# One attention and gated MLP layer on one core: rounded weights turned by DMA transposes, second chunk's keys turned later, squares ahead of a normalisation, last output projection one tile later

## The diff under test

- The 48 transposes of the rounded weights on TensorE, and their three copies on VectorE, are replaced by six transposing DMAs on SP's queue, issued in pass 2 of the last chunk. The layout of wguT changes to match, and the up half is multiplied by hscale in place.
- In the second chunk the four query blocks are turned together at step 11, and the keys one step after the chunk began; the splits on ScalarE and VectorE take the queries first there, and the score step that first reads the new keys waits for their copy.
- ScalarE squares and copies qkv blocks 2 and 3 before it normalises rows of blocks 4 and 5.
- The 12 transposes of WARM[2] are left out.
- O_TILE goes from 4 to 5 and DLAG from 5 to 6.

```diff
-WARM = [36, 24, 12]
+WARM = [36, 24]
...
-TURN_IN_0 = {10: 1, 11: 2}
+
+UNITS = [[0, 1, 2, 3, 4], [1, 2, 3, 4, 0]]
+NT = len(UNITS[0])
+TURN_IN_0 = {11: 4}
...
             plan.append(("T", 1, left_1.pop(0)))
         if n == last0:
 
-            plan += [("V", n - 1), ("V", n)] + [("T", 1, k) for k in left_1]
+            plan += [("V", n - 1), ("V", n)]
+        if c == 1 and n == first[c] + 1:
+            plan.append(("T", 1, left_1.pop(0)))
...
         if c == NCH - 1 and n == first[c] + 51:
             plan.append(("M", 0))
-        if c == NCH - 1 and n in (first[c] + 53, first[c] + 55, first[c] + 57):
-            plan.append(("W", (n - first[c] - 53) // 2))
...
-        wguT = wT[:, 0:2 * 2 * F].rearrange("p (a h) -> p a h", a=2)
+
+        wguT = wT[:, 0:2 * 2 * F]
...
-        DLAG = 5
-        O_TILE = 4
+        DLAG = 6
+        O_TILE = 5
...
+                    if (c, i) == (NCH - 1, 2):
+
+                        sp.wait_ge(w_quant, NPIECE)
+                        sp.wait_ge(v_ready, NCH)
+                        for m in (2, 3, 0, 1):
+                            cols = slice(F * m, F * (m + 1))
+                            sp.dma_start_transpose(wguT[:, cols].rearrange("p (k t) -> p k t", t=128),
+                                                   wq[:, cols]).then_inc(up_turned if m >= 2 else w_turned, 16)
+                        for dt in range(2):
+                            sp.dma_start_transpose(wpT[:, :, 128 * dt:128 * (dt + 1)],
+                                                   wq[:, F * (4 + dt):F * (5 + dt)]).then_inc(w_turned, 16)
...
                 act.wait_ge(rotated, c + 1)
                 if c:
                     act.wait_ge(turned, NT * c)
+                if c:
+                    nc.scalar.copy(qslot(0, BPC, 1), heads(ra)[:, :, 0:HEADS]).then_inc(high_ready, 1)
                 for j in range(2):
                     ins = nc.scalar.copy(krows(j, 2), heads(ra)[:, :, HEADS:QKH])
                 ins.then_inc(high_ready, 1)
-                nc.scalar.copy(qslot(0, BPC, 1), heads(ra)[:, :, 0:HEADS]).then_inc(high_ready, 1)
+                if c == 0:
+                    nc.scalar.copy(qslot(0, BPC, 1), heads(ra)[:, :, 0:HEADS]).then_inc(high_ready, 1)
...
                     if b < 2 * BPC:
                         square(b, src)
                     qkv_rows(b, src)
-                if pb < 2:
+                if pb == 1:
                     normal_pair()
-                    if pb:
-                        normal_pair()
+                    normal_pair()
...
                 if c < 2:
 
+
                     keys = heads(ra)[:, :, HEADS:QKH]
-                    for j in range(2):
-                        ins = nc.vector.tensor_copy(krows(j, 0), keys)
-                    link(ins)
-                    for j in range(2):
-                        ins = nc.vector.tensor_tensor(krows(j, 1), keys, krows(j, 0), ALU.subtract)
-                    ins.then_inc(stack_ready, 1)
+
+                    def split_keys():
+                        for j in range(2):
+                            ins = nc.vector.tensor_copy(krows(j, 0), keys)
+                        link(ins)
+                        for j in range(2):
+                            ins = nc.vector.tensor_tensor(krows(j, 1), keys, krows(j, 0), ALU.subtract)
+                        ins.then_inc(stack_ready, 1)
+
+                    if c == 0:
+                        split_keys()
                     link(nc.vector.tensor_copy(qslot(0, BPC, 0), heads(ra)[:, :, 0:HEADS]))
                     for n in range(BPC):
                         nc.vector.tensor_tensor(qslot(n, n + 1, 2), heads(ra)[:, n:n + 1, 0:HEADS], qslot(n, n + 1, 0),
                                                 ALU.subtract).then_inc(stack_ready, 1)
+                    if c:
+                        split_keys()
                     return
...
-                    elif e[0] == "W":
-                        u = e[1]
-                        dve.wait_ge(w_turned, u + 1)
-                        src = pair16(SLOT[e])
-                        if u == 0:
-                            ins = nc.vector.tensor_copy(wguT[:, :, 0:F], src.rearrange("p (a h) -> p a h", a=2))
-                        elif u == 1:
-                            ins = nc.vector.tensor_scalar(wguT[:, :, F:2 * F], src.rearrange("p (a h) -> p a h", a=2),
-                                                          hscale[:, 0:1], None, ALU.mult)
-                        else:
-                            ins = nc.vector.tensor_copy(wpT[:, :, :], src.rearrange("p (h c) -> p h c", c=C))
-                        ins.then_inc(w_turned_out, 1)
+
+                        dve.wait_ge(up_turned, 2 * 16)
+                        up = wguT[:, 2 * F:4 * F]
+                        nc.vector.tensor_scalar(up, up, hscale[:, 0:1], None, ALU.mult).then_inc(w_turned_out, 1)
...
                         keep_warm(WARM[1])
                 pe.wait_ge(xh_ready, PAIRS)
                 pe.wait_ge(qkv_ready, FIRST_Q)
-                keep_warm(WARM[2])
...
                     if kind == "T":
                         _, c, k = e
-                        pe.wait_ge(stack_ready, NT * c + k + 1)
-                        pe.wait_ge(high_ready, 2 * c + (2 if k else 1))
+                        pe.wait_ge(stack_ready, NT * c + UNITS[c].index(k) + 1)
+                        pe.wait_ge(high_ready, 2 * c + (1 if (k == 0) == (c == 0) else 2))
                         turn(c, k, pairh(SLOT[e])).then_inc(turned, 1)
...
                             u = ("S", n, min(p, UNITS_OF[n] - 1))
                             if p < UNITS_OF[n] and FREED[u]:
                                 pe.wait_ge(*FREED[u])
+                            if (c, i, kind, p) == (1, 0, "a", 0):
+                                pe.wait_ge(turned_out, 2 * NT - len(BY_ACT))
...
-                    elif kind == "W":
-                        u = e[1]
-                        pe.wait_ge(w_quant, NPIECE)
-                        dst = pair16(SLOT[e])
-                        for k in range(16):
-                            if u < 2:
-                                a, r = divmod(k, 8)
-                                col = (8 * u + r) * C + 128 * a
-                            else:
-                                ht, dt = divmod(k, 2)
-                                col = 2 * F // 128 * C + dt * F + 128 * ht
-                            ins = nc.tensor.transpose(dst[:, 128 * k:128 * (k + 1)], wq[:, col:col + 128], identb[:, :])
-                        ins.then_inc(w_turned, 1)
...
                 pe.wait_ge(probs_ready, UBASE[NSTEP])
-                pe.wait_ge(w_turned_out, 3)
+                pe.wait_ge(w_turned_out, 1)
+                pe.wait_ge(w_turned, 4 * 16)
...
-                                ins = mm(pp[:, 2 * (n % 2) + half, :], wguT[:, a, F * half + 128 * ht:F * half + 128 * (ht + 1)],
+                                ins = mm(pp[:, 2 * (n % 2) + half, :], wguT[:, 128 * (2 * (F // 128 * half + ht) + a):128 * (2 * (F // 128 * half + ht) + a + 1)],
...
                         gate_up(n)
                     if n == O_TILE:
                         out_projection(NCH - 1, pair(2), range(BPC))
-                    if n == NCH * NHT + DLAG - 3:
+                    if n == NCH * NHT + 2:
```

More of the change, by code:

```diff
@@ L43 @@
 ACT_NORMAL = (2, 3, 4, 5, 6, 7)
-UNITS = [0, 1, 2, 3, 4]
-NT = len(UNITS)
-TURN_IN_0 = {10: 1, 11: 2}
+UNITS = [[0, 1, 2, 3, 4], [1, 2, 3, 4, 0]]
+NT = len(UNITS[0])
+TURN_IN_0 = {11: 4}
 PAIRS = NBLK // 2
@@ L60, in attention_plan @@
     steps = [(c, i, kind) for c in range(NCH) for i in range(RATIO) for kind in list(range(BPC * c)) + ["a", "b", "c"]]
-    plan = [("T", 0, k) for k in UNITS] + [("Q", FIRST_Q), ("R", 0)]
+    plan = [("T", 0, k) for k in UNITS[0]] + [("Q", FIRST_Q), ("R", 0)]
     last0 = 3 * RATIO - 1
-    left_1 = list(UNITS)
+    left_1 = list(UNITS[1])
     first = {}
@@ L249, in layer_kernel @@
         w_quant = sem("w_quant")
-        w_turned, w_turned_out = sem("w_turned"), sem("w_turned_out")
+        up_turned, w_turned, w_turned_out = sem("up_turned"), sem("w_turned"), sem("w_turned_out")
         rm_scores, rm_done = sem("rm_scores"), sem("rm_done")
@@ L275, in layer_kernel @@
         users = []
-        t_no = o_no = w_no = 0
-        BY_ACT = [("T", 0, UNITS[j]) for j in (1, 3)]
+        t_no = o_no = 0
+        BY_ACT = [("T", 0, UNITS[0][j]) for j in (1, 3)]
         for e in plan:
@@ L295, in layer_kernel @@
                 users.append((e, (maxima_out, 1)))
-            elif e[0] == "W":
-                w_no += 1
-                users.append((e, (w_turned_out, w_no)))
         SLOT = {u: k % 3 for k, (u, _) in enumerate(users)}
@@ L616, in _ @@
                 if e in BY_ACT:
-                    act.wait_ge(turned, NT * e[1] + UNITS.index(e[2]) + 1)
+                    act.wait_ge(turned, NT * e[1] + UNITS[e[1]].index(e[2]) + 1)
```

(25 more changed lines are left out.)

## The computation

```python
# x: (1, 2048, 256) f32; 16 query heads, 4 key/value groups, head size 16
xn = layernorm(x)
q, k, v = xn @ Wq + bq, xn @ Wk + bk, xn @ Wv + bv
q_r = rope(q / (norm(q) + 1e-6) * alpha * 4)
k_r = rope(k / (norm(k) + 1e-6))
y = softmax(where(causal, q_r @ k_r.T / 4, -inf)) @ v
attn = y @ Wo + bo

def ternary_quant(w):                      # groups of 64 weights, bf16
    scale = clip(mean(abs(w_g)), 1e-8)
    return clip(round(w_g / scale), -1, 1) * scale

gate, up = split(xn @ ternary_quant(w_gate_up).T)   # w_gate_up: (2048, 256)
h = silu(gate) * up
out = x + attn + rms_norm(h) @ ternary_quant(w_proj).T   # w_proj: (256, 1024)
```

## Baseline

| | value |
| --- | --- |
| time, median of 3 runs | 420.38 us (420.23 to 421.18) |
| profiled execution, its own time | 419.13 us |
| its span in the profile | 417.4 us |
| TensorE matmul (PE) busy | 377.6 us, 90% |
| ScalarE (ACT) busy | 334.2 us, 80% |
| VectorE (DVE) busy | 277.4 us, 66% |
| GpSimd (POOL) busy | 138.5 us, 33% |
| chain that ended last | PE 38%, ACT 33%, issue 13%, DVE 9% |
| mean granted TensorE clock | 0.998 of full speed |

### One profiled run, no edit

The page is one execution under the profiler, slowest core; times in us unless marked ns, Lnnn a source line. Parts: engine busy times, 40 slices in busy tenths (PEclk is TensorE's granted clock), DMA queues, the critical chain, the costliest instruction groups (busy, mean ns, idle before and its releaser), DMA issues.

```text
span 417.4 us, 7494 instructions
## 1 busy us (share of the span) xinstructions
PE 377.6 (90%) x2866; PEld 151.6 (36%) x2866; DVE 277.4 (66%) x582; ACT 334.2 (80%) x428; POOL 138.5 (33%) x194
## 2 busy tenths in 40 slices
PE   5888877999999998989999899899899799999995
PEld 5566224223222321211222211212133466666664
DVE  5789998996234079994032999995423956666764
ACT  2486895997899889999998999999997466656570
POOL 5830475242220223041400702402003354555450
PEclk9999999999999999999999999999999999999999
DMA  7500011000460001138000102110000000101011
GB/s 171 158 2 0 3 52 52 1 2 0 102 127 26 2 0 39 39 82 147 0 27 2 50 27 75 40 63 2 27 2 25 0 2 2 52 2 51 2 51 55
DMA packets 27947, 16.26 MB, mean 39 GB/s; under 512 B 18561, under 2 KB 25348, under 8 KB 27908
## 3 DMA queue, kind: packets, MB, share of 16 engines
q1 hardware_dynamic: 27456, 15.47, 14.2%
q10 hardware_dynamic: 452, 0.28, 0.2%
HBM read 6.30 MB, written 2.10 MB: 20 GB/s over the span
## 4 chain that ended last, share of the span: by engine, by line
PE 38%; ACT 33%; issue 13%; DVE 9%; POOL 3%; SPq 2%; DMA 1%; ACTq 0%; DVEq 0%
ACT probs L633 32%; PE pp L1302 12%; PE pp L1245 8%; PE pp L1310 6%; PE pp L1224 5%; POOL probs L510 3%; PE pp L1155 3%; PE pp L1095 2%; DMA x<-in_L_attn_x_dram 1%; SPq L383 1%; DVE yden L875 1%; PE pp L1283 1%; PE pp L1265 1%; DVE stacks L1055 1%; PE pp L1123 0%
## 5 line engine op out<-in xcount | busy, mean ns | idle before, releaser
L633 ACT ACTIVATE probs<-pp 128x1024 f32<-128x1024 f32 x272 | 252.4, 1134 | 16.6 <-PE pp L1224 16.5
L1245 PE MATMUL pp<-probs,vst 128*32 128x512 f32 (+3 forms) x1280 | 146.3, 539 | 8.6 <-POOL probs L510 8.5
L510 POOL TENSOR_SCALAR_AFFINE_SELECT probs<-probs 128x256 f32<-128x256 f32 (+1 forms) x112 | 56.5, 522 | 217.3 <-ACT probs L633 215.4
L1224 PE MATMUL pp<-stacks 64*128 64x512 f16 (+3 forms) x640 | 97.7, 351 | 13.9 <-ACT probs L633 4.8
L1224 PEld LDWEIGHTS pp<-stacks 64*128 64x128 f16 x640 | 24.6, 93 | 135.5 <-ACT probs L633 114.1
L539 POOL TENSOR_TENSOR probs<-probs 128x512 f32<-128x512 f32 x27 | 40.9, 1513 | 37.2 <-ACT probs L656 37.2
L1302 PE MATMUL pp<-xh,qkv 128*128 128x512 f16 x128 | 48.5, 379 | 0.0
L1302 PE MATMUL pp<-xl,qkv 128*128 128x512 f16 x128 | 48.5, 379 | 0.0
L1245 PEld LDWEIGHTS pp<-probs,vst 128*32 128x32 f32 x1280 | 27.0, 108 | 54.8 <-issue 37.9
L647 ACT ACTIVATE probs<-pp 128x512 f32<-128x512 f32 x32 | 19.1, 597 | 33.7 <-PE pp L1302 33.5
L1050 DVE TENSOR_TENSOR probs<-probs,pp 128x512 f32<-128x512 f32 x32 | 21.9, 685 | 20.3 <-ACT probs L647 17.4
(11 more groups left out here) (154 smaller groups left out, 372.9 us busy)
## 6 DMA issues: line engine op xcount, KB each, us to landing
x<-in_L_attn_x_dram SPq DMA_DIRECT2D x4, 512.0 KB, 5.1
w<-in_L_ffn_w_gate_up_dram SPq DMA_DIRECT2D x8, 256.0 KB, 2.7
ynum<-yraw SPq DMA_DIRECT2D x16, 128.0 KB, 2.7
yden<-yraw SPq DMA_DIRECT2D x16, 128.0 KB, 2.9
out_dram<-x SPq DMA_DIRECT2D x3, 512.0 KB, 3.0
w<-in_L_ffn_w_proj_dram SPq DMA_DIRECT2D x4, 256.0 KB, 2.7
wqkv<-in_L_attn_Wq_dram SPq DMA_DIRECT2D x1, 256.0 KB, 4.3
wo<-in_L_attn_Wo_dram SPq DMA_DIRECT2D x1, 256.0 KB, 5.4
```

The costliest lines, as they stand in the source:

```text
L510: nc.gpsimd.affine_select(out=d, in_=d, compare_op=ALU.is_ge, fill=0.0, base=0, pattern=[[0, d.shape[1]], [1, BLK]], channel_multiplier=-1 ...
L633: nc.scalar.activation(probs_v[:, n % PRING, 2 * p:2 * p + 2, :], pair(SLOT[("S", n, p)])[:, :, :], ACT.Exp, scale=exp_scale).then_inc(pro ...
L1224: ins = mm(pair(SLOT[u])[:, j, col:col + CH - q0], kst[rows, i, BLK * s:BLK * (s + 1)], qst[rows, c % 2, RATIO // 2 * i + p, q0:CH], start ...
L1245: ins = mm(acc(i)[32 * r:32 * r + 32, q0:CH], vst[:, s, i, :], probs_v[:, n % PRING, bank, col:col + CH - q0], start=s == 0, stop=n == LAS ...
```

## On the chip

Run time went up by 0.59%.

| | before | changed |
| --- | --- | --- |
| median of executions | 420.23 us (7 runs, 419.07 to 421.18) | 422.27 us (7 runs, 421.57 to 424.52) |
| span in the profile | 417.4 us | 421.3 us |
| mean granted TensorE clock in it | 0.998 | 0.996 |

The ratio is 1.0059 with a 95% interval of 1.0035 to 1.0083: the changed kernel is slower, by 2.0 us between the medians and by 2.5 us by the ratio, where 6.2 us less had been forecast.

The account below looks back on a forecast made before the run. Bounds: a serial VectorE chain before attention, ScalarE's exponentials during it, TensorE in gate and down. Terms 1.8 + 1.5 + 1.2 + 1.6 + 0.5 = 6.6 us of 420.4; with some overlap, 414.2 us, range 411.8 to 417.4.

Parts of the forecast that it names:

- five gains: Start 1.8, second chunk 1.5, weights 1.2, output projection 1.6 and longer lag 0.5 us, summing to 6.6 us of 420.4.
- the start: Before attention: squares of blocks 2 and 3 done while the statistics run, cutting VectorE's 2.3 us wait; 1.8 us gained.
- the second chunk: Query copies hide under value matmuls: about 2.0 us of ScalarE's idle time gone, 0.5 back for the keys; net 1.5.
- the output projection: TensorE's 2.14 us wait for the last ynum is filled by a gate tile when one tile later; 1.6 us gained.
- the longer lag: Gate and down stage's end: one more down tile, 0.87 us, behind the last sum of squares covers the serial root; 0.5 us.
- The weights by DMA: ScalarE's idle gaps at the three weight turns, 0.60, 0.29 and 0.34 us, go; 1.2 us gained, no wait expected.
- The risk that the DMAs hold something up: Long DMA transposes on SP's queue delay up half and last numerators: some 8 us stand, about 423 us; slower 0.04.
- VectorE being nearly full there: At the output projection VectorE has little room, so 1.6 us was counted of TensorE's 2.14 us wait.

## Looking back

### Why the prediction was wrong

The prediction added up five gains to 6.6 us less and took 6.2 of them; 2.0 us more came out (422.27 us against 420.23). All five gains are there, but three of them at about half their forecast: 1.09 us for 1.8 at the start, 0.75 for 1.5 in the second chunk, 0.85 for 1.6 at the output projection. The step that failed is that nothing was charged for VectorE, which works through its instructions in program order: the longer lag and the keys' later turn each made it wait, with other engines' work behind it.

1. **Main cause: the lag of the down products and VectorE's addition.** The prediction took the longer lag (down products six tiles behind the gate products, not five) as a gain of 0.5 us at the end, and left out what else depends on it. VectorE adds a finished chunk to x at tile 3 of the next chunk and makes h of tile 4 only then. With a lag of five, the down product that it waits for comes right behind gate tile 4, and VectorE waits 1.5 us. With six it comes behind gate tile 5, VectorE waits 4.1 us, and TensorE stops 1.7 us for h two gate tiles on, at each of three chunk borders. From the first to the last sum of squares, the same work in every kernel, the kernel before took 61.49 us and the changed kernel 67.08. With the addition moved to tile 4 and nothing else, the changed kernel took 417.57 us in place of 422.27, and this stretch 61.49 us. The longer lag and the later projection alone, put into the kernel before, took 422.99 us against 420.87, and this stretch 67.08. So the collision costs 5.6 us.

   The lag's own gain is the down product that runs behind the last sum of squares and not ahead of the first: 0.87 us, where 0.5 was forecast. There it is hidden, as the prediction said: from the last sum of squares to VectorE's last additions both kernels take 4.41 us. The kernel's end then came 2.9 us behind the last of these additions, not 3.6, so that another 0.7 us were gained; only the stores of the last rows are left there, and no run shows why they were done sooner.

2. **Second cause: the keys' later turn.** Forecast: 2.0 us gained at the chunk's start, 0.5 given back. The gain was 1.64 us, and 0.89 came back by the first output projection, 0.81 of it as a gap between exponentials. ScalarE before, then in the changed kernel:

```profile
69.79 3.77 ACT L633 ACTIVATE probs<-pp 128x1024 f32<-128x1024 f32 x4 [4.63 <-PE pp L1224]
```

```profile
67.06 3.77 ACT L645 ACTIVATE probs<-pp 128x1024 f32<-128x1024 f32 x4 [2.99 <-PE pp L1248]
...
72.10 7.44 ACT L645 ACTIVATE probs<-pp 128x1024 f32<-128x1024 f32 x8 [0.81 <-PE pp L1248]
```

   Missed was VectorE's queue: the reciprocals and the rotation for chunk 2 stand behind the copy of the keys, so VectorE stood still for 4.3 us and started them 3.7 us later. It freed the PSUM pair of the first output projection at 100.9 us, TensorE waited 2.7 us for it, and 3.7 us went between 97.6 and 108 us, in which the granted clock also fell to 1.2 GHz. With the first reciprocal put into VectorE's gap and nothing else, the changed kernel took 419.57 us, and this stretch 6.65 us, as in the kernel before, in place of 10.35. How much of the 3.7 us is the clock isn't told apart in one profile. An estimate from executions whose mean clock was 1.000: the two of the changed kernel took 421.57 and 422.17 us, the six with the reciprocal moved 419.39 on average, so the wait costs about 2.5 us without the clock, and the clock is the smaller part.

   The Trainium skill, in "Perfetto Trace Analysis", Optimization Strategy, advises to look for the gaps on the engine whose time one wants to shorten, and for what ends them. ScalarE's gap of 4.63 us at 65 us is such a gap, and it was closed in part; the gap that the cure opened lay on VectorE, and was paid for 30 us later.

3. **Squares ahead of the normalisation.** The forecast of 1.8 us was too high: 1.09 us. VectorE's wait of 2.3 us for the squares did shrink to 0.3 us, and its reduction began 2.0 us earlier (20.32, not 22.32 us). But now its small instructions run while GpSimd (POOL) normalises eight blocks, and take about twice as long; before, almost all of them came after it. VectorE and GpSimd in the changed kernel, then VectorE before, in their timelines:

```profile
22.92 0.50 DVE L688 TENSOR_SCALAR rb<-nvb 128x80 int32<-128x80 int32 x1
23.46 0.54 DVE L690 TENSOR_TENSOR nva<-rb 128x80 f32<-128x80 f32 x1
```

```profile
20.12 4.33 POOL L495 TENSOR_SCALAR probs<-x,rstd,nmr 128x256 f32<-128x256 f32 x8 [0.82 <-DVE nmr L706]
```

```profile
24.95 0.20 DVE L676 TENSOR_SCALAR rb<-nvb 128x80 int32<-128x80 int32 x1
25.19 0.24 DVE L678 TENSOR_TENSOR nva<-rb 128x80 f32<-128x80 f32 x1
```

   The instructions of GpSimd take 0.54 us each (4.33 over 8), which is the pace that VectorE falls to; from the squares to the keys' split the lead shrank from 2.0 us to 1.1. The Trainium skill, in "SBUF — State Buffer", SBUF: two separate sides, says that the two engines share a pair of ports, and that an instruction of GpSimd and one of VectorE that needs this pair, by its mode or by two inputs in SBUF while GpSimd reads SBUF, exclude each other until the one that came first has ended. By that rule, these rows agree. No run took GpSimd's work away, so the cause of the longer instructions rests on the rows alone.

4. **The weights by DMA.** Forecast 1.2 us. ScalarE's three gaps (0.60, 0.29 and 0.34 us) are closed; the last 56 exponentials run in one piece:

```profile
266.03 51.58 ACT L645 ACTIVATE probs<-pp 128x1024 f32<-128x1024 f32 x56 [0.41 <-PE pp L1248]
```

   From the start of these 56 exponentials to ScalarE's next instruction the changed kernel took 51.60 us, against 53.14 before (263.77 to 316.91): 1.54 us gained. Over the whole stretch from 108 us to the last value products 1.14 us are left of it, since one gap near 221 us was 0.48 us longer in this execution (1.52 us, against 1.04 before); no run shows why.

   The risk that the DMAs hold something up did not come true. The transposing DMAs were issued from 295.06 us and SP's queue was free again at 304.28:

```profile
295.06 5.38 SPq L428 DMA_TRANSPOSE qkv<-wq  x4
300.88 3.40 SPq L431 DMA_TRANSPOSE qkv<-wq  x2
319.87 0.48 SPq L408 DMA_DIRECT2D ynum<-yraw  x1
```

   VectorE scaled the up half at 303.85 us, at once behind hscale, and the last numerators went out at 319.87 us, right behind the copy that they need.

5. **Output projection one tile later.** Forecast 1.6 us, measured 0.85 us. Up to the first sum of squares 1.72 us were gained, but 0.87 of them are the down product that the longer lag leaves for later (four have run by then, not five). TensorE's wait of 2.14 us for ynum, the last normalised attention output, is gone, but 1.34 us of waiting for h appear ahead of the projection:

```profile
329.16 0.39 PE L1314 MATMUL pp<-xh,qkv 128*128 128x512 f16 x1 [1.34 <-DVE probs L1066]
```

   That is 0.80 us less waiting. The prediction had allowed 0.5 us for VectorE being nearly full there, and VectorE took 1.34, so this term was counted at twice its size.

The sum, by stretches of the profile: 1.09 + 1.64 - 0.89 + 1.14 + 0.85 + 0.87 + 0.7 = 5.4 us gained, 3.7 and 5.6 lost, 3.9 us more in the span. With both orders repaired (the addition at tile 4, the reciprocal in the gap) the kernel took 413.97 us, which is near the 414.2 us forecast for the change. In part that is luck, since three of the gains fell short of the forecast. The spans of the profiles differ by 5.3 us (417.4 and 412.1), and the 0.7 us at the end are among them. The medians differ by 6.9 us (420.87 and 413.97), but the kernel before's 22 executions in that series had mean clocks from 0.985 to 0.998, and the best of them, 419.19 us, lies 5.3 us above the best of the repaired kernel's four, 413.85 us.

### What to carry to other kernels

When one engine's work is moved later, look at who waits for it by position in an in-order queue, and list what stands behind that wait: here the cost fell on work that has nothing to do with the moved piece, once 30 us later. A pipeline's lag is tied to every place where another engine consumes its last stage, so the two are moved together. Here a wait that grew at every chunk border by the same amount was cured by the place of one group of instructions. And when a stretch between two marks gets shorter, count the work in it: a piece may only have been moved past the mark.

### What the hardware showed beyond that

- An instruction of VectorE on 80 elements, 0.24 us long in most rows, took 2.30 us at 84.06 us of the kernel before, beside an addition of GpSimd from 83.91 us that took 2.36. So a short instruction in a serial chain took as long here as the other engine's long one. A reduction of VectorE was not slowed: 1.49 us at 20.32 us of the changed kernel, beside GpSimd's instructions, and 1.49 us at 85.16 us without them.
- Scaling 128x2048 bf16 took VectorE 0.75 us in SBUF and 1.28 us when it read PSUM. The Trainium skill, in "VectorE: DVE Perf Modes", Why PSUM operands drop a tier, says that an operand in PSUM rules out the modes that use both read ports. By that rule, the two durations agree.
- A transposing DMA of 128x1024 bf16 held SP's queue for 1.3 us (5.38 over 4) into the gate and up weights, and 1.7 us (3.40 over 2) into the down weights, whose destination has a gap of 128 columns between blocks.
